# Stage borders of a Mamba, expert and attention decoder layer put in another order, and the last feed-forward row split into two column parts

### What is the reference?

```python
# block 1: selective scan, then 8 experts, the best 2 for each token
dA = exp(dt[..., None] * A);  h = h * dA + (dt * xc)[..., None] * B;  y = einsum('bdn,bn->bd', h, C)
residual = (y + xc * D_param) * silu(z) @ out_proj_w.T + x
flat = rmsnorm(residual, ln_ff_w);  topv, topi = top_k(softmax(flat @ router_w.T), 2)
moe = sum over the 2 experts e of prob[e] * (silu(flat @ w1[e].T) * (flat @ w3[e].T)) @ w2[e].T
x = layernorm(x + moe)
# block 2: cross attention to 64 context tokens, 16 heads of 128
q = rmsnorm(x @ Wq, gq);  k = rmsnorm(ctx @ Wk, gk);  v = ctx @ Wv
x = layernorm(x + softmax(q @ k.T / sqrt(128)) @ v @ Wo)
# block 3: feed-forward of width 704 with fp8 rounding of activations and weights, one scale for each row
g, u = qlinear(x, w_gate), qlinear(x, w_up);  t = silu(g) * u
x = layernorm(x + qlinear(t, w_down))
```

### What does the change do?

Four places change.

- Scan to experts: a part of tile 0's projection goes ahead of the last scan unit. The projection of tile 3 goes behind the transposes of the second half. GpSimd masks `w_down` after the first row gather instead of before it, and the load of `w_k` waits for the first two row gathers.
- Experts to attention: `moe_out` is read in four parts. The second half's adds and variances go behind those of the first. The three spreads of weight scales use PSUM banks 4 to 7 and lie between the transposes and the first scores and queries. The transposes of the second half go behind the queries of tile 0.
- The last layer norm of tiles 0 to 3 goes from VectorE to ScalarE, behind the result of tile 6.
- For the last tile, rounding, transposes and the down projection go in columns 0 to 511 and 512 to 703.

Semaphores are merged or renamed to suit (`ld_down`, `ld_out` to `ld_late`; `ld_k`, `ld_qT`, `ld_q` to `ld_kq`; `x1_done`, `out_done` to `x_normed`).

```diff
@@ SyncE
             sp.wait_ge(s["xT_psum"], 2)
-            load(w_k, inp["w_k"], "ld_k")
+            sp.wait_ge(s["ld_rows"], 32)
+            load(w_k, inp["w_k"], "ld_kq")
...
-            for half in range(2):
+            for part in range(4):
                 for k in range(2):
-                    at = 1 + k * T + half * HALF
-                    load(y_got[k][:, half * HALF_TILES:(half + 1) * HALF_TILES, :], moe_out[at:at + HALF, :].rearrange("(i p) d -> p i d", p=P), f"gathered{half}")
-            load(w_q, inp["w_q"], "ld_q")
+                    at = 1 + k * T + part * 2 * P
+                    load(y_got[k][:, 2 * part:2 * part + 2, :], moe_out[at:at + 2 * P, :].rearrange("(i p) d -> p i d", p=P), f"gathered{part}")
+            load(w_q, inp["w_q"], "ld_kq")
@@ GpSimd
-            pool.wait_ge(s["spread_done"], 2)
-            pool.wait_ge(s["ld_down"], 16)
-            pool.tensor_tensor(w_raw[2], w_raw[2], down_mask.unsqueeze(1).to_broadcast([P, KD, FF]), ALU.mult).then_inc(s["masked"], 1)
...
             gather_rows(row_of[:, 0:1])
+            pool.wait_ge(s["spread_done"], 2)
+            pool.wait_ge(s["ld_late"], 32)
+            pool.tensor_tensor(w_raw[2], w_raw[2], down_mask.unsqueeze(1).to_broadcast([P, KD, FF]), ALU.mult).then_inc(s["masked"], 1)
             pool.wait_ge(s["xT_psum"], 2)
             gather_rows(row_of[:, 1:2])
...
-            rstd("eps3", "rstd_x1", 1, slice(0, TILES))
+            for half in range(2):
+                rstd("eps3", "rstd_x1", half + 1, half_tiles[half])
@@ ScalarE
+            take_scales(0)
+            take_result_half(0)
+            take_scales(1)
+            take_scales(2)
             mean_squares(0, 0, 1, 2, 3)
+            take_result_half(1)
...
-                nc.scalar.activation(t_in, prod, ACT.Identity, scale=tinv[:, 0:1]).then_inc(s["t_in_ready"], 1)
-                act.wait_ge(s["t_in_ready"], t + 1)
-                nc.scalar.activation(t_size, t_in, ACT.Abs, scale=ROUND_AT).then_inc(s["t_size_ready"], 1)
+                for n, at in enumerate(HIDDEN_PARTS[t]):
+                    nc.scalar.activation(t_in[:, at], prod[:, at], ACT.Identity, scale=tinv[:, 0:1]).then_inc(s["t_in_ready"], 1)
+                    act.wait_ge(s["t_in_ready"], t + n + 1)
+                    nc.scalar.activation(t_size[:, at], t_in[:, at], ACT.Abs, scale=ROUND_AT).then_inc(s["t_size_ready"], 1)
...
             scale_hidden(7)
+            act.wait_ge(s["out_shift"], 1)
+            for i in range(OUT_PARTS[0].start, OUT_PARTS[0].stop):
+                nc.scalar.activation(x[:, i, :], x[:, i, :], ACT.Identity, bias=ms[:, i:i + 1], scale=rs[:, i:i + 1]).then_inc(s["early_out"], 1)
             take_hidden(7)
@@ VectorE
-            variances("bn3", "eps3", slice(0, TILES))
+            add_results(0)
+            add_results(1)
+            variances("bn3", "eps3", half_tiles[0])
+            add_results(2)
             dve.wait_ge(s["rstd_x1"], 1)
-            normalise("x1_done", slice(0, HALF_TILES))
-            dve.wait_ge(s["x1T_psum"], 1)
-            nc.vector.tensor_copy(x1T[:, 0, 0:HALF], ps[:, 0, :]).then_inc(s["x1T_done"], 1)
-            normalise("x1_done", slice(HALF_TILES, TILES))
-            dve.wait_ge(s["x1T_psum"], 3)
-            nc.vector.tensor_copy(x1T[:, 0, HALF:T], ps[:, 4, :]).then_inc(s["x1T_done"], 1)
+            normalise("x_normed", half_tiles[0])
+            take_result_half(0)
+            add_results(3)
+            variances("bn3", "eps3", half_tiles[1])
+            dve.wait_ge(s["rstd_x1"], 2)
+            normalise("x_normed", half_tiles[1])
...
             take_up(7)
-            variances("bn5", "eps5", OUT_PARTS[0])
             product(7)
             scale_of_hidden(7)
+            variances("bn5", "eps5", OUT_PARTS[0])
+            add_result(6)
             dve.wait_ge(s["rstd_out"], 1)
-            normalise("out_done", OUT_PARTS[0])
-            add_result(6)
+            nc.vector.scalar_tensor_tensor(ms[:, OUT_PARTS[0]], mv[:, OUT_PARTS[0], 0:1].rearrange("p a b -> p (a b)"), -1.0, rs[:, OUT_PARTS[0]],
+                                           ALU.mult, ALU.mult).then_inc(s["out_shift"], 1)
             round_hidden(7)
@@ TensorE
+                    if unit == UNITS - 1:
+                        pe.wait_ge(s["ld_late"], 32)
+                        project_out(0, (0, 1))
...
-            project_out(0)
+            project_out(0, (2, 3))
+            project_out(1, range(CI))
+            project_out(2, range(CI))
             pe.wait_ge(s["ym_done"], TILES)
             transpose_gated(1, range(CI))
-            project_out(1)
+            for tile in range(3, TILES):
+                project_out(tile, range(CI))
...
             transpose_x1(0)
-            pe.wait_ge(s["ld_q"], 16)
+            spread_scales(1)
+            pe.wait_ge(s["kv_out"], kv[0])
             pe.wait_ge(s["x1T_done"], 2)
             scores_of(0)
+            spread_scales(2)
+            pe.wait_ge(s["ld_kq"], 48)
+            queries_of(0, 0, 1, 2, 3)
+            pe.wait_ge(s["spread_done"], 5)
             transpose_x1(1)
-            queries_of(0, 0, 1, 2, 3)
             queries_of(1, 0, 1, 2, 3)
```

More of the change, by code:

```diff
@@ L232, in build @@
         OUT_PARTS = (slice(0, TILES // 2), slice(TILES // 2, TILES - 1), slice(TILES - 1, TILES))
+        hidden_at = (hidden_T, ps[:, 1, 0:FPAD // 2].bitcast(BF16))
+        HIDDEN_PARTS = [(slice(0, FF),)] * (TILES - 1) + [(slice(0, HALF), slice(HALF, FF))]
+        HIDDEN_CHUNKS = [(range(FCH),)] * (TILES - 1) + [(range(HALF // P), range(HALF // P, FCH))]
         block = ctx.enter_context(nc.Block())
@@ L274, in _ @@
             load(w_outT[:, :, :], inp["w_outT"], "ld_proj")
-            load(w_raw[2], inp["w_down"], "ld_down")
-            load(w_out[:, :, 0:D], inp["w_out"], "ld_out")
+            load(w_raw[2], inp["w_down"], "ld_late")
+            load(w_out[:, :, 0:D], inp["w_out"], "ld_late")
             sp.wait_ge(s["tables"], 1)
@@ L317, in _ @@
             sp.wait_ge(s["xT_psum"], 2)
-            load(w_k, inp["w_k"], "ld_k")
+            sp.wait_ge(s["ld_rows"], 32)
+            load(w_k, inp["w_k"], "ld_kq")
             sp.wait_ge(s["hn_stored"], 48)
-            load(w_qT, inp["w_qT"], "ld_qT")
+            load(w_qT, inp["w_qT"], "ld_kq")
             sp.wait_ge(s["routed"], 1)
@@ L327, in _ @@
             sp.wait_ge(s["y_stored"], total * 16)
-            for half in range(2):
+            for part in range(4):
                 for k in range(2):
-                    at = 1 + k * T + half * HALF
-                    load(y_got[k][:, half * HALF_TILES:(half + 1) * HALF_TILES, :], moe_out[at:at + HALF, :].rearrange("(i p) d -> p i d", p=P), f"gathered{half}")
-            load(w_q, inp["w_q"], "ld_q")
+                    at = 1 + k * T + part * 2 * P
+                    load(y_got[k][:, 2 * part:2 * part + 2, :], moe_out[at:at + 2 * P, :].rearrange("(i p) d -> p i d", p=P), f"gathered{part}")
+            load(w_q, inp["w_q"], "ld_kq")
             o = out.rearrange("b s d -> (b s) d").rearrange("(i p) d -> p i d", p=P)
             for tiles in OUT_PARTS:
-                sp.wait_ge(s["out_done"], tiles.stop)
+                if tiles.start:
+                    sp.wait_ge(s["x_normed"], HALF_TILES + tiles.stop)
+                else:
+                    sp.wait_ge(s["early_out"], tiles.stop)
                 sp.dma_start(o[:, tiles, :], x[:, tiles, :]).then_inc(s["stored"], 16)
@@ L807, in _, with take_scales, take_result_half @@
                 step += 1
-            for m in range(3):
+            def take_scales(m):
                 act.wait_ge(s["spread_psum"], 3 + m)
+                bank = (4, 6, 4)[m]
                 width = (FCH, FCH, KD)[m] * P
-                nc.scalar.activation(scale_rows[m], ps[:, 0:2, :].rearrange("p a b -> p (a b)")[:, 0:width], ACT.Identity).then_inc(s["spread_done"], 1)
-            for half in range(2):
+                nc.scalar.activation(scale_rows[m], ps[:, bank:bank + 2, :].rearrange("p a b -> p (a b)")[:, 0:width], ACT.Identity).then_inc(s["spread_done"], 1)
+            def take_result_half(half):
                 act.wait_ge(s["x1T_psum"], 2 * half + 2)
                 nc.scalar.activation(x1T[:, 1, half * HALF:(half + 1) * HALF], ps[:, 4 * half + 1, :], ACT.Identity).then_inc(s["x1T_done"], 1)
-                if half == 0:
-                    act.wait_ge(s["rstd_x1"], 1)
             def mean_squares(t, *groups):
@@ L1374, in _ @@
                 diagonals(diag[m], w_scale[:, m, 0:chunks], chunks).then_inc(s["counted"], 1)
[L1376 to L1386, removed]
             def variances(stats, eps, tiles):
@@ L1399, in normalise, with add_results, take_result_half @@
                     nc.vector.tensor_scalar(x[:, i, :], x[:, i, :], mv[:, i, 0:1], rs[:, i:i + 1], ALU.subtract, ALU.mult).then_inc(s[done], 1)
-            variances("bn3", "eps3", slice(0, TILES))
-            dve.wait_ge(s["rstd_x1"], 1)
```

(90 more changed lines are left out.)

16 lines of the change are left out of this document (9 added, 7 removed).

### What did one profiled run look like?

One profiled execution on the slowest core, in us unless ns is written; L12 is line 12 of the kernel. 1 busy time (PEld: TensorE's weight loads), 2 busy tenths in 40 slices (PEclk: granted clock), 3 DMA queues, 4 the chain that ended last, 5 costly groups with the idle time before them and its releaser, 6 DMA issues.

```text
span 671.8 us, 10803 instructions
## 1 busy us (share of the span) xinstructions
PE 594.8 (89%) x3597; PEld 455.5 (68%) x3597; DVE 469.8 (70%) x775; ACT 392.0 (58%) x861; POOL 293.1 (44%) x229
## 2 busy tenths in 40 slices
PE   5999787888787899989899999999979999999773
PEld 2554676777776787678798889899844555655441
DVE  6989989999899966624325543542462788998986
ACT  4689899999999926323214231311535566578641
POOL 6020199998899986123321234243111233333301
PEclk9999799999999999889899999999989999999997
DMA  7001551211111116414224441411520000000001
GB/s 270 2 0 33 180 238 48 63 49 56 39 64 47 32 48 236 152 75 157 90 99 157 165 155 41 153 45 31 173 94 0 1 0 0 1 1 1 1 0 63
DMA packets 18127, 51.42 MB, mean 77 GB/s; under 512 B 3714, under 2 KB 9475, under 8 KB 16420
## 3 DMA queue, kind: packets, MB, share of 16 engines
q1 hardware_dynamic: 15108, 41.43, 17.7%
q0 software_dynamic: 2688, 7.34, 3.5%
q10 hardware_dynamic: 288, 2.10, 0.8%
HBM read 45.95 MB, written 4.92 MB: 76 GB/s over the span
## 4 chain that ended last, share of the span: by engine, by line
PE 55%; ACT 19%; DVE 10%; DMA 7%; issue 5%; POOL 3%; POOLq 0%; SPq 0%; DVEq 0%; ACTq 0%
PE ps L1995 12%; ACT arena L618 10%; PE ps L2003 8%; ACT arena L629 7%; PE ps L2064 7%; PE ps L2053 4%; PE ps L2085 3%; DMA moe_out<-arena,result_now 3%; PE ps L1852 2%; PE ps L1654 2%; PE ps L1663 2%; POOL arena L413 2%; DMA arena<-hn_rows,row_of 1%; PE ps L1675 1%; DMA arena<-hn_rows,row_now 1%
## 5 line engine op out<-in xcount | busy, mean ns | idle before, releaser
L413 POOL TENSOR_TENSOR arena<-arena 128x1024 f32<-128x1024 f32 x64 | 151.1, 2373 | 43.2 <-DVE arena L1218 38.3
L1218 DVE TENSOR_TENSOR_SCAN arena<-arena,ps 128x1024 f32<-128x1024 f32 x64 | 146.0, 2285 | 11.8 <-POOL arena L413 7.2
L1995 PEld LDWEIGHTS ps<-arena 128*128 128x128 f32 x924 | 106.4, 192 | 5.5 <-issue 4.2
L1995 PE MATMUL ps<-arena 128*128 128x128 f32 x924 | 107.7, 276 | 1.0 <-DVE arena L1315 0.3
L1809 PE MATMUL ps<-ident,arena 128*128 128x128 f32 x512 | 70.1, 282 | 29.6 <-ACT arena L629 20.7
L796 ACT ACTIVATE arena<-ps 128x256 f32<-128x256 f32 x63 | 24.1, 383 | 111.2 <-PE ps L1995 111.1
L618 ACT ACTIVATE arena<-arena,a_neg 128x510 f32<-128x510 f32 x128 | 84.5, 708 | 6.4 <-DVE arena L1218 6.4
L1809 PEld LDWEIGHTS ps<-ident,arena 128*128 128x128 f32 x512 | 56.7, 143 | 42.4 <-ACT arena L629 40.4
L629 ACT ACTIVATE arena<-arena,b_tok 128x512 f32<-128x512 f32 x128 | 84.3, 708 | 0.0
L1827 PE MATMUL ps<-ident,arena 128*128 128x128 f32 x512 | 66.5, 273 | 0.5 <-POOL arena L413 0.5
L2003 PE MATMUL ps<-arena 128*128 128x256 f32 x252 | 61.1, 394 | 0.0
(11 more groups left out here) (289 smaller groups left out, 998.2 us busy)
## 6 DMA issues: line engine op xcount, KB each, us to landing
arena<-in_w_moe SPq DMA_DIRECT2D x8, 2176.0 KB, 9.2
arena<-c_dram SPq DMA_DIRECT2D x32, 256.0 KB, 3.2
arena<-in_w_o ACTq DMA_DIRECT2D x1, 2048.0 KB, 8.7
arena<-in_w_qT SPq DMA_DIRECT2D x1, 2048.0 KB, 11.1
arena<-moe_out SPq DMA_DIRECT2D x4, 512.0 KB, 5.6
arena<-in_w_q SPq DMA_DIRECT2D x1, 2048.0 KB, 11.4
x<-in_x SPq DMA_DIRECT2D x2, 512.0 KB, 4.5
arena<-in_w_in SPq DMA_DIRECT2D x2, 512.0 KB, 5.7
```

The costliest lines, as they stand in the source:

```text
L413: pool.tensor_tensor(in_chunks(hC[:, unit % 2, :]), in_chunks(h[:, unit % 2, :]), c_bc[:, m % C_BUFS, :].unsqueeze(1).to_broadcast([P, 2, ...
L1218: nc.vector.tensor_tensor_scan(h[:, k, :], dA[:, k, :], ps[:, 2 * k:2 * k + 2, :].rearrange("p a b -> p (a b)"), 0.0, ALU.mult, ALU.add).t ...
L1995: ins = nc.tensor.matmul(ps[:, bank, c * P:(c + 1) * P], w13[:, k, chunk * P:(chunk + 1) * P], xT[:, k, :], start=(k == 0), stop=(k == KD ...
```

### What were the times without the change?

| what | value |
|---|---|
| median of 3 runs | 676.55 us (674.85 to 676.79) |
| the profiled execution's own time | 673.63 us |
| its span | 671.8 us |
| mean granted clock of TensorE | 0.977 of full |
| busy: PE / DVE / ACT / POOL | 594.8 / 469.8 / 392.0 / 293.1 us |
| chain that ended last: PE / ACT / DVE / DMA / issue / POOL | 55 / 19 / 10 / 7 / 5 / 3% |

### What was expected?

The prediction took a chain of waits across three borders as the bound, with TensorE the limit behind the experts. Gains 3.7 + 6.8 + 0.5 = 11.0 us took 676.55 to 665.5 us, range 662.0 to 670.5.

### What happened to the run time?

Change in run time: -1.7%.

| what | before | after |
|---|---|---|
| median | 675.84 us (674.85 to 676.79, 4 runs) | 664.03 us (663.64 to 664.29, 4 runs) |
| ratio | 1 | 0.9825, interval 0.9807 to 0.9843 |
| the profiled execution: own time, span | 673.63, 671.8 us | 664.29, 662.5 us |
| mean granted clock of TensorE | 0.977 | 0.981 |

The kernel is 11.8 us faster, where 11.0 were forecast, and 664.03 us lies in the range of 662.0 to 670.5. The span is 9.3 us shorter and the profiled executions' own times differ by 9.3 us too; the medians differ by 2.5 us more, so stages of the two traces can be compared only to some 2 us.

The account below looks back on a forecast made before the run.

Parts of the forecast that it names:

- Between experts and attention: Last expert to first scores and queries: first scores near 494.3 us, queries near 499.6 instead of 506.4; gain 6.8 us.
- the scores falling from 6.05 to 3.4 us: First attention scores on TensorE: they take 6.05 us where later ones take 3.4; part of the 6.8 us.
- The read in quarters: Read of moe_out behind the experts: with parts of a quarter VectorE's adds start some 2 us earlier.
- Between scan and experts: Scan's end through router to experts: mask, projection order and weight loads together give 3.7 us.
- Taking the mask of w_down off the router's path: Router's VectorE chain: some 2.3 us go; the moved mask holds softmax operations back, which costs about 1.
- Holding w_k back from the row gathers: Second row gather, where TensorE waited 2.39 us beside 4 MB of weights: the weights wait instead; gain 2 us.
- The third gather: Row gathers ahead of the experts: the third shares the queues with the delayed weights; allowed for in the 2 us.
- the way to a slower kernel: Later w_k and w_qT delay several expert gathers and scatters 5 us each; attention swallows its earlier start; near 679 us; slower 0.02.
- The projection order: Scan's last projections: TensorE's projection 1.7 us shorter, but ScalarE's squares wait for GpSimd's gathers, so 0.4 us counted.
- The tail: Last tile: normalisation goes to ScalarE, but four operations replace two and a norm still precedes the last add; gain 0.5 us.

### Why was the forecast right on the whole, and where it missed?

The forecast was 665.5 us, a gain of 11.0; measured were 664.03 us, a gain of 11.8. The main cause is the two stage borders, about half each. With the border between experts and attention alone put back the kernel took 670.28 us, 6.2 more than the changed one. With the border between scan and experts alone put back it took 669.34 us, 5.3 more. Together that is 11.5, and the traces give the last tile another 0.5. That each border brings something is shown: the fastest executions with one put back took 666.76 and 666.83 us, the slowest of the changed kernel 664.29. How much is known only to some 2 or 3 us, and part of it is clock: with a mean granted clock of 0.983 or more the two took 666.76 to 668.14 us, with less 669.02 to 673.96, while the changed kernel took 663.64 to 664.29 with 0.981 to 0.987.

A pair of traces that met the same conditions gives a second account. The old order with only a semaphore's place in the list moved took 674.45 us, the old time. Against its trace the key products behind the last expert start 5.9 us earlier in the changed kernel, the stretch from there to the first queries is 4.9 us shorter, and the tail 0.5: 11.3 in all. The forecast had 3.7, 6.8 and 0.5. So its sum came out right partly by luck: the first border was taken about 2 us too small and the second about 2 us too large, as it counted first scores at half clock that only one trace had met.

**Between experts and attention, forecast 6.8, measured 6.2 in the median and 4.9 in traces without half clock.** The mechanism held: with the first half normalised by itself and the three spreads of weight scales in separate PSUM banks, TensorE goes from the key products through spread, transposes, spread, scores and queries without a wait. From the key products' start to the first queries it takes 21.1 us with the change, plus 1.0 for transposes that now come later, and 27.1 with the border put back. In the old order TensorE waited 0.99 us twice for ScalarE to empty the one bank, 1.42 us for the whole normalisation and 0.78 us for the transposed tile. In the time axis of the old trace, that is with the 2.8 us added by which the key products now start earlier, the scores would start at 493.6 and the queries at 498.5; forecast were 494.3 and 499.6.

The first pair of traces seems to say more: queries 7.9 us earlier on that axis. Some 2.5 of them are half clock, which the profiled execution of the old kernel met. Windows of the kernel before (window, its length, then busy us of PE, PEld, DVE, ACT, POOL with instruction counts, granted clock, DMA share, GB/s):

```profile
496.00:498.00 2.00, 0.78 (x6) 0.81 (x7) 1.07 (x4) 0.20 (x1) 0.00 (x0) 0.90 0.00 0
...
500.00:502.00 2.00, 2.00 (x3) 0.74 (x3) 0.00 (x0) 0.00 (x0) 0.00 (x0) 0.50 0.04 8
```

And of the kernel after, at its first scores and in the late loop:

```profile
490.00:492.00 2.00, 2.00 (x7) 1.08 (x6) 2.00 (x6) 1.11 (x2) 0.00 (x0) 1.00 0.04 8
...
612.00:614.00 2.00, 0.81 (x6) 0.51 (x6) 1.97 (x5) 1.65 (x5) 1.58 (x1) 1.00 0.00 0
616.00:618.00 2.00, 1.52 (x8) 0.64 (x7) 1.30 (x2) 1.60 (x4) 0.00 (x0) 0.50 0.00 0
```

TensorE was busy for 0.78 us of two ahead of the old first scores, and ran them at 0.50 of its clock, 1.2 of 2.4 GHz: 6.05 us instead of 3.60. The Trainium skill's "TensorE: Matmul & The Clock Gate", section "HAM oscillation — how this bites in real kernels", says that waits between groups of matmuls throttle the engine again so that the next group starts cold. This case agrees only in part: of three traces with the same four waits ahead of the first scores, one has half clock, and in the other two, one with TensorE busy for 0.65 us of two there, the scores took 3.67 us at full clock. The changed kernel had full clock at the scores but met such a stretch at 614 to 621 us, also behind a piece with TensorE busy for 0.81 of two. Against the kernel with `moe_out` read in halves, whose trace has no such stretch, it took 2.0 us longer from the queries to the end. So the clock is not the main part of what the border is worth. The forecast counted it all the same: its 6.8 holds the scores falling from 6.05 to 3.4 us. How often the old order meets half clock there stays open.

**The read in quarters, said to start VectorE's adds 2 us earlier, as a part of those 6.8.** It did so (they start 5.6 us behind the key products instead of 7.7), but little hung on it: with halves read again and all else as changed the kernel took 663.54 us against 664.03, and only 1.3 us show at the first transposes. Whether those are worth anything at the end is inside the spread of the times. The forecast put no price of its own on this step, and named TensorE as the limit behind it, which fits: the order on TensorE brings the gain without the quarters.

**Between scan and experts, forecast 3.7, measured 5.3.** There were three terms.

- Taking the mask of w_down off the router's path, 2.3 less 1 for what it holds back instead. The operation fell from 2.58 to 0.29 us, and another one rose from 0.23 to 3.70 beside the moved mask; from the first gather's issue to the first expert it costs 1.4. With the projection order held fixed, the whole stretch from router to first expert fell from 18.99 to 18.08 us. So 0.9 net, where 1.3 were forecast. A VectorE operation with two SBUF inputs took 2.58 and 3.70 us beside GpSimd's mask, each ending within 0.2 us of it, and 0.29 and 0.23 without it. The Trainium skill's "SBUF — State Buffer", section "🔬 SBUF: two separate sides", says that GpSimd and a VectorE operation with two SBUF inputs exclude each other for a whole instruction, and that whichever starts first has the ports. The four durations agree with the first; the second is not seen in the record, where the 3.70 us operation starts at 276.72, 0.74 us ahead of the mask.
- Holding w_k back from the row gathers, 2. The wait for the second gather went (2.39 and 2.43 us in the two traces of the old kernel, 1.35 with the border put back), and the stretch from first expert to its second matmuls fell to 5.23 us, from 6.80 with the border put back and from 7.87 in the old order with the moved semaphore. That is 1.6 to 2.6 us, so the term was about right; it was not put back alone, and the profile has 3 MB of weights beside that gather (1 of w_k, 2 of w_qT), not the forecast's 4. The third gather, which was said to take its share of the queues' time, never made TensorE wait. A later gather's wait fell from 1.63 to 0.35 us, and the stretch from the second matmuls to the key products by 1.3 us, against the kernel with the border put back; but the old order with the moved semaphore has 0.36 us and 183.4 us there, the changed one with the old projection 183.1, so this is hardly the load's doing. That w_k or w_qT would hold expert gathers and scatters back, the way to a slower kernel, did not occur.
- The projection order, 0.4. Put back alone it cost 1.3 us (665.29 us, inside the interval), and in its trace the key products start 1.8 us later. The forecast kept only 0.4 of 1.7 us because GpSimd's gathers would hold ScalarE back. In the traces the router starts 3.6 us earlier with the new order, though TensorE idled 4.22 us ahead of it for VectorE and then ran the value products in 3.18 us instead of 1.97.

The border is thus 5.3 us by the times and 5.9 by the pair of traces, where 3.7 were forecast. The one term that came out clearly larger is the order of the projection, by 0.9 us in the times and 1.4 in the traces; what is left of the difference is not assigned to a single term.

**The tail, forecast 0.5.** By the two traces the stretch from the last product to the last operation of VectorE fell from 11.35 to 10.88 us, 0.47. It was not put back alone.

One reading was unsafe and did no harm: the old trace's router started at 261.35 us, the changed one's at 265.29, which looks like 4 us lost. The same old instructions with only a semaphore's name moved took 674.45 us, the old time, and started the router at 268.88. Of the traces of all eight kernels only the one that the forecast was read from is without this late start; how many of the executions without a trace are is not known.

### What carries over to other kernels?

At a border between stages, look for the engine that is idle while small steps in a fixed order pass to and fro, here TensorE at four waits of 0.8 to 1.4 us, and interleave independent pieces through separate PSUM banks; the new order had its gain without the earlier input. Where a large weight load is issued beside a small gather that TensorE waits for (here 1.35 to 2.43 us), let the load wait for the gather. Before a gain or a loss of 2 to 4 us is read from a pair of traces, see whether a stretch at half clock lies in one of them, and look at the same place in a third execution.

### What did the runs show of the hardware?

**Late releases while indirect gathers are issued.** From 243 to 258 us GpSimd issues 12 indirect gathers. In 7 of the 8 kernels' traces ScalarE and VectorE are released late in that stretch, at steps of about 2.1 us, though the matmuls that they wait for have ended. Timeline of the kernel after:

```profile
250.90 0.60 ACT L726 ACTIVATE arena<-ps 128x512 f32<-128x512 f32 x1 [0.89 <-issue]
253.03 0.60 ACT L726 ACTIVATE arena<-ps 128x512 f32<-128x512 f32 x1 [1.54 <-remote]
253.68 7.39 PE L1882 MATMUL ps<-arena 128*128 128x264 f32 x32 [1.70 <-issue]
257.34 0.42 DVE L1257 TENSOR_TENSOR arena<-x,ps 128x256 f32<-128x256 f32 x1 [7.89 <-remote]
```

VectorE took tile 3's result at 257.34 us, where the matmuls had ended at 251.98. It does not come from the new semaphore numbers: the changed kernel has it with the old numbers too. Only the first trace of the kernel before is without it, and there GpSimd issued its 12 gathers at the same pace. Its cause stays open.

**Half clock is met at different places by the same work.** Kernels that differ in nothing behind 500 us had a slow stretch of the clock at 614 us (after), at 612 us but half as long (other semaphore numbers), at 645 us (projection order put back) or none (halves read again). Such a stretch cost 2.0 us in the first of these and 2.45 us at the old kernel's first scores, as much as several of the terms above.
